# Splitting nine tile places another way: five for adj's tiles as loaded and four for their high parts, instead of six and three

### What is the reference?

```python
deg = jnp.sum(A, axis=1, keepdims=True)                       # L0, with A and with A.T
L0 = (A / where(deg > 0, deg, 1)) @ X @ W_in + (A.T / ...) @ X @ W_out
L1 = relu(inv_deg[:, None] * A_prime @ x @ W.T + b)           # A_prime = alpha*A + (1-alpha)*I
h = elu(cheb_conv(x, adj, W0, b0)); L2 = elu(cheb_conv(h, adj, W1, b1))
    # cheb_conv: Tx1 = L @ x; Tx2 = 2*(L @ Tx1) - Tx0; x@W[0] + Tx1@W[1] + Tx2@W[2] + b
L3 = agnn(agnn(x))   # softmax(where(a > 0, beta * xn @ xn.T, -1e9)) @ x, then leaky, twice
x = _layernorm(x + Lk(x, adj, ...))                           # for k = 0, 1, 2, 3
```

### What does the change do?

The two rings keep nine places of 8 KB per partition between them; one of them goes from the raw tiles to the high parts. A load of tile T thus waits for the end of tile T-5 on TensorE instead of T-6, and the rounding of tile T for the end of tile T-4 instead of T-3. The constants, which GpSimd loads once a given tile has landed, follow tile 4 instead of tile 5, since there are only five semaphores of loads.

```diff
@@ -20,8 +20,8 @@
     KT = 4
     NG = NT // KT
     TILE = KT * CH
-    RAW = 6
-    HIGH = 3
+    RAW = 5
+    HIGH = 4
     FR = 4
@@ -171,7 +171,7 @@
         X_PARTS = (slice(0, 2), slice(2, 8), slice(8, 16), slice(16, NT))
 
         X_SPLIT = {2: slice(0, 8), 6: slice(8, 16), 12: slice(16, NT)}
-        CONSTS_AFTER = 5
+        CONSTS_AFTER = 4
```

### What does the profiler show before the change?

One profiled execution on the slowest core, in us unless ns is written; L12 is line 12 of the kernel. 1 busy time (PEld: TensorE's weight loads), 2 busy tenths in 40 slices (PEclk: granted clock), 3 DMA queues, 4 the chain that ended last, 5 costly groups with the idle time before them and its releaser, 6 DMA issues. The chain is left out here.

```text
span 2368.1 us, 33689 instructions
## 1 busy us (share of the span) xinstructions
PE 2301.6 (97%) x12860; PEld 1974.5 (83%) x12860; DVE 2038.7 (86%) x2711; ACT 1606.6 (68%) x2047; POOL 275.3 (12%) x323
## 2 busy tenths in 40 slices
PE   8999998999999999999999889999999799999997
PEld 5888876788888888888888779999998699999996
DVE  5878997999988888888899888888888689999995
ACT  6777775777777666677777666666667566666664
POOL 1000012111000000000043401111111111111111
PEclk9999999999999999999999999999999899999999
DMA  9999997899999999999999744444444345544440
GB/s 385 399 361 363 388 345 274 331 365 375 382 379 380 345 345 341 343 377 378 363 358 365 278 134 145 143 146 147 147 146 143 126 141 150 152 150 148 150 132 14
DMA packets 108141, 623.73 MB, mean 263 GB/s; under 512 B 12752, under 2 KB 13136, under 8 KB 50640
## 3 DMA queue, kind: packets, MB, share of 16 engines
q1 hardware_dynamic: 103344, 608.22, 71.1%
q0 software_dynamic: 4640, 13.38, 1.7%
HBM read 613.16 MB, written 8.39 MB: 262 GB/s over the span
## 5 line engine op out<-in xcount | busy, mean ns | idle before, releaser
L648 DVE TENSOR_TENSOR low_ring<-raw_ring,high_ring 128x2048 fp32r<-128x2048 f32 x439 | 1001.0, 2290 | 152.1 <-ACT high_ring L1104 92.9
L1104 ACT ACTIVATE high_ring<-raw_ring 128x2048 fp32r<-128x2048 f32 x320 | 611.2, 1915 | 204.8 <-PE psum L475 200.0
L470 PE MATMUL psum<-high_ring,xs 128*128 128x512 f32 x1280 | 505.7, 395 | 0.0
L471 PE MATMUL psum<-high_ring,xs 128*128 128x512 f32 x1280 | 498.6, 389 | 0.0
L1262 ACT ACTIVATE pt_h<-psum 128x512 fp32r<-128x512 f32 x512 | 296.2, 599 | 283.3 <-PE psum L582 272.5
L965 DVE TENSOR_TENSOR pt_l<-psum,pt_h 128x512 fp32r<-128x512 f32 x512 | 341.5, 687 | 109.6 <-ACT pt_h L1262 103.1
L570 PE MATMUL psum<-pt_h,xs 128*128 128x256 f32 x2048 | 421.5, 289 | 2.3 <-DVE pt_l L965 2.2
L475 PE MATMUL psum<-low_ring,xs 128*128 128x512 f32 x1280 | 344.5, 391 | 8.7 <-DVE low_ring L648 8.7
L570 PEld LDWEIGHTS psum<-pt_h,xs 128*128 128x128 f32 x2048 | 334.1, 190 | 12.4 <-DVE pt_l L965 7.6
L553 PE MATMUL psum<-xs,q_h 128*128 128x512 f32 x1024 | 305.9, 421 | 17.7 <-DVE q_l L943 12.2
L953 DVE CUSTOM_DVE_ANT_0 ring<-psum,ring 128x1024 f32<-128x1024 f32 x256 | 312.1, 1219 | 5.9 <-PE psum L553 5.9
(11 more groups left out here) (153 smaller groups left out, 2027.5 us busy)
## 6 DMA issues: line engine op xcount, KB each, us to landing
raw_ring<-in_adj_t_dram SPq DMA_DIRECT2D x320, 1024.0 KB, 5.0
ring<-in_adj_dram SPq DMA_DIRECT2D x256, 512.0 KB, 3.8
raw_ring<-in_adj_r_dram SPq DMA_DIRECT2D x64, 1024.0 KB, 6.0
raw_ring<-in_adj_dram SPq DMA_DIRECT2D x63, 1024.0 KB, 7.0
x_d<-tmp_r POOLq DMA_DIRECT2D x16, 256.0 KB, 5.1
xr<-x_d POOLq DMA_DIRECT2D x8, 256.0 KB, 7.3
h_d<-hy POOLq DMA_DIRECT2D x16, 128.0 KB, 2.3
x_s<-x_d POOLq DMA_DIRECT2D x16, 128.0 KB, 4.5
```

The source lines that it names most:

```text
L470: nc.tensor.matmul(o, xs[p % 2][:, 0, u, :], high[:, j, :], start=(u == 0), stop=False)
L471: nc.tensor.matmul(o, xs[p % 2][:, 1, u, :], high[:, j, :], start=False, stop=False)
L648: nc.vector.tensor_tensor(flat(low_tile(T)), raw_tile(T), flat(high_tile(T)).bitcast(fp32), ALU.subtract).then_inc(low_made, 1)
L1104: nc.scalar.activation(flat(high_tile(T)), raw_tile(T), ACT.Copy).then_inc(high_made, 1)
```

### What were the times without the change?

| | |
|---|---|
| median of three executions | 2372.83 us (2369.67 to 2372.9) |
| the profiled execution | 2369.87 us, its span 2368.1 us |
| TensorE busy over the span | 2301.6 us (97%) |
| VectorE, ScalarE busy over the span | 2038.7 us (86%), 1606.6 us (68%) |
| sweeps, 60 to 320 us: TensorE, VectorE, ScalarE | 260.00, 221.58, 193.06 us of 260; DMA share 0.98 |
| a pass, 860 to 1100 us: the same | 240.00, 203.73, 169.50 us of 240; DMA share 0.93 |
| end of the passes, 1100 to 1400 us: the same | 286.88, 269.10, 204.60 us of 300; DMA share 0.85 |

### What was expected?

TensorE was taken to set the pace in sweeps and passes at 2.72 us a tile. Gains and losses of 2 to 4 us cancel and attention stays untouched, giving 2373 us, range 2365 to 2383 us.

### What happened to the run time?

The edit hardly moved the run time (+0.19%).

The changed kernel takes 2375.93 us (median; 2372.24 to 2380.59) against 2371.41 us (2369.67 to 2374.51) for the kernel before, measured beside it: a ratio of 1.0019, 95% interval 1.0012 to 1.0026, or 4.5 us. The spread of the single times grew as well, from 4.8 to 8.4 us. The profiled execution took 2376.01 us, its span 2374.2 us, 6.1 us over the span before, so the two profiled executions lie a little further apart than the medians. One execution in all, with four raw places, was in a slow state, over 1.5% above the fastest of its kernel, and is left out of its median and ratio.

The account below looks back on a forecast made before the run.

Parts of the forecast that it names:

- No change that counts: Whole kernel: 2373 us predicted, chance 0.6 of within 0.2%, 0.16 of faster, 0.24 of slower.
- The forecast of the mechanism: Sweeps and passes: the tile's wait moves from TensorE to the load; cost comes only through loads that arrive too late.
- gains and losses of 2 to 4 us would cancel: Sweeps and passes: shorter low-part stalls against late loads, 2 to 4 us each way; attention layers untouched.
- The gain of 2 us: Sweeps and passes: half a microsecond more lead shortens TensorE's five waits for low parts by perhaps 2 us together.
- the lead of the high part: Passes: time the high part is ready ahead of TensorE, 3.5 us before the change and 4.0 us after.
- the five stalls behind low parts: Sweeps and passes: TensorE waited for a low part 5 times, 10.6 us in all, bounding the gain at about 10 us.
- the slowest load: Passes: a load of 10.6 us would now hold TensorE for 1.6 us; such loads are rare.
- Few and small stalls in the sweeps: Sweeps: lead falls from 3.5 to 2.8 us, at worst 0.9 us; enough, with perhaps a few small stalls.
- The way it could end slower: Sweeps: DMA share 0.98, one load fewer in flight leaves gaps; 0.1 us for each of some 110 tiles, 2384 us.

### Why was the prediction right, and where its sum was off?

- **Main cause.** The change cost 4.5 us (2371.41 to 2375.93 us) because a tile's load now starts one tile, 2.72 us, later, and late landings reach TensorE. With the raw place taken away, three high places as before and the constants after tile 4, the kernel took 2375.81 us, as slow as the whole change. With the constants put back after tile 5 the changed kernel still took 2374.47 us, 3.15 us over the kernel before beside it (2371.32 us). With six raw places kept and the fourth high place added it took 2371.84 us, as fast as the kernel before. With one more place moved, four raw and five high, it took 2441.47 us.
- **No change that counts: held, narrowly.** The prediction gave 2373 us with a range to 2383 us, and 0.6 for a change within 0.2%. The measured ratio of 1.0019 lies just inside, and its interval (1.0012 to 1.0026) reaches over that bound, so it took some luck to end inside. The forecast of the mechanism held: ScalarE's wait in the passes moved from TensorE (200.0 us before, 5.1 us after) to the loads (184.8 us after), and in the sweeps and passes loads that arrive too late are the only price that was seen to reach TensorE. What didn't hold is that gains and losses of 2 to 4 us would cancel: only the loss came.
- **The gain of 2 us did not come.** The prediction let the lead of the high part grow by half a microsecond and took 2 us off the five stalls behind low parts. In the passes the waits of TensorE's weight loads for low parts went from 10.6 us, 5 times, to 12.1 us, 8 times, those of its matmuls stayed at 8.7 us, 4 times, and the kernel with six raw and four high places was 1.0002 of the kernel before (0.9993 to 1.0011). The longest of these stalls, three of 1.9 to 3.5 us between 399 and 415 us, stand at the turn from the sweeps into the first pass in both kernels; they don't answer to a longer ring of high parts.
- **The step that was short: a lead counted for the high part alone, for all passes at once.** The prediction took 5.0 us for a load in the passes, added the 1.92 us of the rounding, and found the high part 4.0 us early; it let only the slowest load hold TensorE, for 1.6 us. It left VectorE out of that lead and took one median for all passes. In the first pass VectorE was busy 204.26 of 210 us, which leaves little to make up a late high part, and from 580 to 640 us loads landed in 7.8 us in the median, before and after alike. With six raw and three high places ScalarE waited on loads only 2.6 us in all passes; with five raw places landings as slow made TensorE idle 2.4 us from 430 to 640 us, where it had idled 0.1 us. Of these 2.4 us, 2.0 us are three waits for a step of the first pass that VectorE does behind its low parts (L763). That VectorE's full schedule is what passes the delay on is read from these rows; no run tried it by itself.
- **Few and small stalls in the sweeps: right in kind, underrated.** The profiled execution of the changed kernel lost 0.1 us in the sweeps after the start. Other kernels with five raw places lost 0.8 to 2.3 us there, and those with six 0.1 us at most. Where the loss falls varies from one execution to the next, so a single trace of the change shows one sample of it; the spread of the times grew from 4.8 to 8.4 us.
- **The way it could end slower** was put in the sweeps, as a steady 0.1 us for each of some 110 tiles, and 2384 us. Nothing steady appeared with five places: the loss came in single stalls, for the changed kernel in the first pass and at its end. With four raw places it did come everywhere: 20 us in the sweeps and 43 us in the passes.
- **Open.** About 1 us of the profiled difference lies at the start, ahead of the first products of the sweeps. With the constants after tile 5 again the changed kernel took 2374.47 us and lost 0.1 us there, but kernels with six raw places also started 1.0 to 1.4 us later in their profiled executions, so that part isn't settled. Why loads take 4.6 us at one time and over 9 us at another isn't settled either: without the stores of the first pass the changed kernel took 2374.07 us and still lost 4.0 us over sweeps and passes, though none of it in the first pass from 440 us on.

### What carries over to other kernels?

When the places of a chain of rings are split anew, count the slack to the last consumer, not the next one: load, rounding, subtraction and only then the matmul, in the stage where the second engine is full, and with the slowest landings of that stage rather than the median of all. A producer that idles because the ring ahead of it is full (200 us here) isn't asking for more places; the kernel with one place more there measured 1.0002. Nor is its waiting for loads a loss in itself: in that kernel ScalarE waited 39.7 us for loads in the passes and TensorE lost nothing. A load ring on the edge also showed in the spread of times (5.3 to 8.4 us in the four kernels with five raw places, 3.2 to 5.2 us in those with six), and one place further (2441.47 us) the cost is no longer small.

### What did the runs show of the hardware that was not expected?

The same 1 MB load took between 4.6 and 10.6 us to land within the passes of one execution of the kernel before. Two kernels with the same rings, six raw and four high places, differed by the addresses of small tensors in the on-chip memory and took 2374.59 and 2371.84 us; in the slower one the attention layers took 1030.3 us against 1028.5 us, in one profiled execution each. Which tensor, and by what, wasn't tried.

Early in the kernel one late high part cost twice. In the timeline of the kernel after, TensorE had waited 2.04 us, and then eight matmuls took 3.37 us; behind a later wait, of 1.48 us, they took 2.08 us:

```profile
29.77 3.37 PE L415 MATMUL psum<-high_ring,xs 128*128 128x512 f32 x8 [2.04 <-ACT high_ring L1101]
...
38.66 2.08 PE L415 MATMUL psum<-high_ring,xs 128*128 128x512 f32 x8 [1.48 <-ACT high_ring L1101]
```

The granted clock from 24 to 40 us is 0.89 in this execution, part of it at the lower of the two levels (1.2 GHz), against 1.00 before. It was 0.89 also with five raw and three high places and without the stores of the first pass, where TensorE had waited 2.41 and 2.37 us at that place, and 0.94 with four raw places. In the three other kernels and the kernel before, whose constants follow tile 5, it had waited 1.24 to 1.29 us, and the clock stayed at 1.00. That the earlier constants make the high part late there wasn't shown.
